# A one-core vision block: GpSimd's weight low parts later and in halves, second values sooner

## The edit

GpSimd's splits of expert 0's weights wait until both groups' normalised rows have their low parts (`s_nlo`). Every one of GpSimd's weight instructions becomes two of half the width, with a semaphore each. ScalarE writes the second group's values one step sooner and its high parts of expert 1's weights in other places: two before the first near rows, one before and one behind the second exponentials. TensorE makes the second group's values before its second scores.

```diff
@@ split_low_w1 (GpSimd) @@
             pool.wait_ge(s_w1hi, e * 2 + 1)
-            nc.gpsimd.tensor_tensor(ws[:, W1L:W1L + F], st[:, 0:F], ws[:, W1H:W1H + F].bitcast(F32),
-                                    ALU.subtract).then_inc(s_w1m, 1)
+            for c, s_done in ((0, s_w1m), (F // 2, s_w1m2)):
+                nc.gpsimd.tensor_tensor(ws[:, W1L + c:W1L + c + F // 2], st[:, c:c + F // 2],
+                                        ws[:, W1H + c:W1H + c + F // 2].bitcast(F32), ALU.subtract).then_inc(s_done, 1)
 
             pool.wait_ge(s_w1m, e + 1)
+            pool.wait_ge(s_w1m2, e + 1)
             pool.wait_ge(s_w1hi, e * 2 + 2)
-            nc.gpsimd.tensor_tensor(ws[REM:P, W1R:W1R + F], st[REM:P, F:2 * F],
-                                    ws[REM:P, W1R:W1R + F].bitcast(F32), ALU.subtract).then_inc(s_w1lo, 1)
+            for c, s_done in ((0, s_w1lo), (F // 2, s_w1lo2)):
+                nc.gpsimd.tensor_tensor(ws[REM:P, W1R + c:W1R + c + F // 2], st[REM:P, F + c:F + c + F // 2],
+                                        ws[REM:P, W1R + c:W1R + c + F // 2].bitcast(F32),
+                                        ALU.subtract).then_inc(s_done, 1)
             pool.wait_ge(s_w1lo, e + 1)
+            pool.wait_ge(s_w1lo2, e + 1)
@@ split_low_w2 (GpSimd) @@
-            nc.gpsimd.tensor_tensor(w2v[:, :, 0:D], st[:, 2 * F:].rearrange("p (c n) -> p c n", c=FC),
-                                    w2v[:, :, D:].bitcast(F32), ALU.subtract).then_inc(s_w2lo, 1)
+            for c, s_done in ((0, s_w2lo), (FC // 2, s_w2lo2)):
+                nc.gpsimd.tensor_tensor(w2v[:, c:c + FC // 2, 0:D],
+                                        st[:, 2 * F + c * D:2 * F + (c + FC // 2) * D].rearrange(
+                                            "p (c n) -> p c n", c=FC // 2),
+                                        w2v[:, c:c + FC // 2, D:].bitcast(F32), ALU.subtract).then_inc(s_done, 1)
@@ GpSimd's program @@
             rstd(0, 1)
+            pool.wait_ge(s_nlo, G)
             split_low_w1(pool, 0, 0)
             split_low_w2(pool, 0, 0)
@@ ScalarE's program @@
             values(0)
+            act.wait_ge(s_emb, G)
+            act.wait_ge(d_stage[1], 16 * STAGE_DMAS)
+            split_high(1, 0)
+            split_high(1, 1)
             near_rows(0)
             transposed_q(1)
             exponentials(0)
+            values(1)
             near_rows(1)
             transposed_p(0)
-            values(1)
+            split_high(1, 2)
             exponentials(1)
+            split_high(1, 3)
             transposed_p(1)
-            act.wait_ge(s_emb, G)
-            act.wait_ge(d_stage[1], 16 * STAGE_DMAS)
-            split_high(1, 0)
             for g in range(G):
...
             nc.scalar.activation(table_in[:], neg_half[:, 0:1], ACT.Gelu)
-            split_high(1, 1)
-            split_high(1, 2)
-            split_high(1, 3)
@@ TensorE's program @@
             transposed_k(1)
+            values(2)
+            values(3)
+            strided_scores(1)
+            near_by_heads(1)
             repeated_v(0)
             repeated_v(1)
-            strided_scores(1)
-            near_by_heads(1)
             transposed_p(0)
-            values(2)
-            values(3)
             near_scores(1)
```

More of the change, by code:

```diff
@@ L247, in vit_tower @@
         s_mm1, s_gelu, s_ghi, s_glo, s_mm2 = (sem(n) for n in ("s_mm1", "s_gelu", "s_ghi", "s_glo", "s_mm2"))
-        s_w1hi, s_w2hi, s_w1m, s_w1lo, s_w2lo = (
-            sem(n) for n in ("s_w1hi", "s_w2hi", "s_w1m", "s_w1lo", "s_w2lo"))
+        s_w1hi, s_w2hi, s_w1m, s_w1lo, s_w2lo, s_w1m2, s_w1lo2, s_w2lo2 = (
+            sem(n) for n in ("s_w1hi", "s_w2hi", "s_w1m", "s_w1lo", "s_w2lo", "s_w1m2", "s_w1lo2", "s_w2lo2"))
         s_evl, s_acc, s_dve = (sem(n) for n in ("s_evl", "s_acc", "s_dve"))
@@ L434, in _ @@
                     sp.wait_ge(s_w1lo, i * 2 + slot - 1)
+                    sp.wait_ge(s_w1lo2, i * 2 + slot - 1)
                     sp.wait_ge(s_w2lo, i * 2 + slot - 1)
+                    sp.wait_ge(s_w2lo2, i * 2 + slot - 1)
                     load_expert(sp, i * 2 + slot, slot)
@@ L1123, in layer1 @@
                     pe.wait_ge(s_w1m, i * 2 + j // FC + 1)
+                    pe.wait_ge(s_w1m2, i * 2 + j // FC + 1)
                     pe.wait_ge(s_w1lo, i * 2 + j // FC + 1)
+                    pe.wait_ge(s_w1lo2, i * 2 + j // FC + 1)
                 triple(ps[:, HPB[j % 4], :], lambda a: n2t[:, a, :],
@@ L1133, in layer2 @@
                     pe.wait_ge(s_w2lo, i * 2 + slot + 1)
+                    pe.wait_ge(s_w2lo2, i * 2 + slot + 1)
                 pe.wait_ge(s_glo, i * (2 * FC) + j + 1)
@@ L1146, in _ @@
             pe.wait_ge(s_w1m, 1)
+            pe.wait_ge(s_w1m2, 1)
             pe.wait_ge(s_w1lo, 1)
+            pe.wait_ge(s_w1lo2, 1)
             transposes(0, n2, s_n, lambda t: TT + t + 1, N2B, s_n2t, s_ndup)
@@ L1199, in steps @@
                             pe.wait_ge(s_w2lo, E)
+                            pe.wait_ge(s_w2lo2, E)
                         if j < 2 * FC - 2:
```

## The computation

```python
def reference(x, ...):
    h = _L0_tok_ref(x, ln_gamma, ln_beta, w, b)          # shifted patches, LayerNorm, projection to 192
    h = h + _L0_attn_ref(_layernorm(h), qkv_w, qkv_b, out_w, out_b)
    h = h + _L0_ffn_ref(_layernorm(h), router_w, w1, b1, w2, b2)
    return h

def _L0_attn_ref(x, qkv_w, qkv_b, out_w, out_b):         # 12 heads of 16, S = 64
    q, k, v = split(x @ qkv_w.T + qkv_b)
    attn = where(mask, q @ k.T * 16 ** -0.5, -inf)       # causal keys j % 8 == 0, and j == i, j == i - 1
    return (softmax(attn) @ v) @ out_w.T + out_b

def _L0_ffn_ref(x, router_w, w1, b1, w2, b2):            # 8 experts, the 2 largest logits of each token
    for e in range(8):
        h = gelu(flat @ w1[e] + b1[e])                   # 192 -> 768
        out = out + w_e * (h @ w2[e] + b2[e])            # 768 -> 192
    return out
```

## Where the time went without the edit

| what | value |
|---|---|
| median of 3 runs | 201.43 us (200.71 to 201.55) |
| the profiled execution's own time | 201.66 us |
| its span in the trace | 199.9 us |
| PE busy | 178.9 us (89%) |
| DVE busy | 142.8 us (71%) |
| ACT busy | 115.4 us (58%) |
| POOL busy | 77.6 us (39%) |
| chain that ended last | PE 69%, DVE 11%, issue 6%, DMA 5%, ACT 3%, POOL 2% |

### Its profile

The page is one execution under the profiler, slowest core; times in us unless marked ns, Lnnn a source line. Parts: engine busy times, 40 slices in busy tenths (PEclk is TensorE's granted clock), DMA queues, the critical chain, the costliest instruction groups (busy, mean ns, idle before and its releaser), DMA issues.

```text
span 199.9 us, 3458 instructions
## 1 busy us (share of the span) xinstructions
PE 178.9 (89%) x1136; PEld 154.3 (77%) x1136; DVE 142.8 (71%) x319; ACT 115.4 (58%) x206; POOL 77.6 (39%) x102
## 2 busy tenths in 40 slices
PE   0599999985798987698999999999999999999994
PEld 0489749954566845577899999989989999989894
DVE  5487994498908638449976976878869869778753
ACT  2485753741221428456569579677596696785540
POOL 7873001125805051187034546266245344462000
PEclk9999999999859999999999999999999999999999
DMA  6999999100010177002700280450630810000002
GB/s 123 223 303 298 260 225 227 29 0 2 0 39 3 31 260 183 3 0 69 208 3 0 65 210 0 135 141 2 183 93 2 239 34 2 0 3 0 0 0 79
DMA packets 14691, 18.38 MB, mean 92 GB/s; under 512 B 2435, under 2 KB 10744, under 8 KB 14678
## 3 DMA queue, kind: packets, MB, share of 16 engines
q1 hardware_dynamic: 14134, 18.19, 34.3%
q10 hardware_dynamic: 544, 0.03, 0.2%
HBM read 17.44 MB, written 0.39 MB: 89 GB/s over the span
## 4 chain that ended last, share of the span: by engine, by line
PE 69%; DVE 11%; issue 6%; DMA 5%; ACT 3%; POOL 2%; SPq 2%; DVEq 0%; POOLq 0%; ACTq 0%
PE ps L371 30%; PE ps L1140 16%; PE ps L1142 7%; DMA early<-in_x 4%; DVE big_r L1215 3%; PE ps L826 2%; PE ps L1002 2%; PE ps L1184 1%; PE ps L1183 1%; DVE merge L1286 1%; PE ps L1182 1%; DVE norm L1393 1%; PE ps L939 1%; PE ps L828 1%; DMA shifted<-shifted 1%
## 5 line engine op out<-in xcount | busy, mean ns | idle before, releaser
L371 PE MATMUL ps<-big_r,wsplit 128*128 128x512 f32 (+1 forms) x255 | 62.8, 383 | 0.0
L1140 PE MATMUL ps<-wsplit,big_r 128*128 128x384 f32 x168 | 49.7, 355 | 0.7 <-DVE big_r L1215 0.7
L751 ACT ACTIVATE early<-ps,b1t 128x512 f32<-128x512 f32 x48 | 32.8, 683 | 29.8 <-PE ps L371 29.8
L1215 DVE TENSOR_TENSOR big_r<-early,big_r 128x512 fp32r<-128x512 f32 x48 | 38.4, 802 | 16.1 <-ACT big_r L333 15.6
L371 PEld LDWEIGHTS ps<-big_r,wsplit 128*128 128x128 f32 x255 | 43.1, 188 | 6.4
L1142 PE MATMUL ps<-wsplit,big_r 128*128 128x192 f32 x168 | 42.1, 250 | 0.0
L1140 PEld LDWEIGHTS ps<-wsplit,big_r 128*128 128x128 f32 x168 | 31.5, 188 | 3.0 <-DVE big_r L1215 0.9
L1142 PEld LDWEIGHTS ps<-wsplit,big_r 128*128 128x128 f32 x168 | 32.0, 190 | 1.3
L333 ACT ACTIVATE big_r<-early 128x512 fp32r<-128x512 f32 x48 | 30.3, 632 | 1.5
L1550 DVE SCALAR_TENSOR_TENSOR merge<-sq,gates,merge 128x192 f32<-128x192 f32 x32 | 26.9, 864 | 0.0
L1574 DVE SCALAR_TENSOR_TENSOR t_a<-ps,gates,merge 128x192 f32<-128x192 f32 x28 | 10.3, 412 | 6.3 <-PE ps L1142 6.3
(11 more groups left out here) (227 smaller groups left out, 290.3 us busy)
## 6 DMA issues: line engine op xcount, KB each, us to landing
stage<-in_L_ffn_w SPq DMA_DIRECT2D x4, 576.0 KB, 6.1
early<-in_L_ffn_w SPq DMA_DIRECT2D x4, 576.0 KB, 5.8
shifted<-in_L_tok_w SPq DMA_DIRECT2D x6, 288.0 KB, 9.6
early<-in_x SPq DMA_DIRECT2D x3, 512.0 KB, 7.0
stage<-in_L_ffn_w SPq DMA_DIRECT2D x4, 384.0 KB, 4.0
stage<-in_L_ffn_w SPq DMA_DIRECT2D x8, 192.0 KB, 4.9
early<-in_L_ffn_w SPq DMA_DIRECT2D x4, 384.0 KB, 3.2
early<-in_L_ffn_w SPq DMA_DIRECT2D x8, 192.0 KB, 3.8
```

Of the source, the lines that this page charges most:

```text
L371: mm = nc.tensor.matmul(dst, lhs, rhs, start=(first and n == 0), stop=(last and n == 4))
L751: nc.scalar.activation(gf[:, j % NG], ps[:, HPB[j % 4], :], ACT.Gelu, bias=b1t[:, bass.ds(k, 1)]).then_inc(s_gelu, 1)
L1140: nc.tensor.matmul(ps[:, AB[t], 0:2 * D], g_hi[:, j % NG, tok], w2c, start=(f == 0), stop=False)
L1215: return nc.vector.tensor_tensor(o, a, b, op)
```

## On the chip

Change in run time: -4.0%.

The changed kernel takes 193.82 us (median of 4, 192.03 to 196.26), the kernel before 201.49 us (median of 4): a ratio of 0.960 (95% interval 0.951 to 0.970), 7.7 us less. The profiled execution of the changed kernel took 196.26 us and is the longest of its four; it reached the first group's normalisation 1.87 us later than the one of before, ahead of anything that the change touches, and its clock fell once behind the new orders. Its span is 194.5 us, against 199.9.

The account below looks back on a forecast made before the run. Short waits between the first LayerNorm and first expert, where no engine is full, were taken to set the time: 3.0 + 2.0 + 0.9 + 1.3 + 0.5 - 0.4 = 7.3, so 201.4 - 7.3 = 194.1 us, range 191.8 to 197.4.

Parts of the forecast that it names:

- VectorE behind GpSimd: Second group's two normalisations, 3.73 us beside GpSimd's weight part: starting GpSimd's low parts behind the normalised rows' frees 3.0 us.
- The clock: TensorE from about 53.5 to 60 us: without the idle stretch its clock should hold, gaining 2.0 of 3.4 us lost.
- Second values sooner: Second group's GpSimd products stop waiting for the shifted-values copy: 2.0 us, less 1.1 for value products before second scores, 0.9.
- ScalarE's copies: Three weight copies leave the stretch at 78.20 us, where they held up the last columns: 1.3 us.
- Halves: First expert: VectorE's 3.76 us behind one GpSimd weight part stalled TensorE 0.7 us; half-width instructions give 0.5 us.
- Costs: Extra GpSimd instructions and ScalarE's two copies ahead of the near rows cost 0.4 us.
- The rival of the forecast: Thinned TensorE work drops the clock elsewhere, old slow stretch kept, ScalarE's copies delay near rows: 203.5 us; chance slower 0.03.
- the two terms for the orders: Second group's products freed from the shifted-values copy, 0.9 us, and ScalarE's weight copies moved off the last columns, 1.3 us.

## Looking back

### Why the prediction was right

The forecast was 194.1 us, from six terms; the kernel takes 193.8. The main cause of the gain is one stop ahead of the first scores of attention. VectorE's two normalisations of the second group stood 3.7 us behind GpSimd's weight instructions, TensorE ran dry, as the window of the kernel before shows (its first engine number is TensorE's busy time), and its clock fell to 0.50.

```profile
48.00:50.00 2.00, 0.33 (x4) 0.09 (x2) 2.00 (x2) 0.19 (x2) 1.92 (x2) 1.00 0.02 4
```

With nothing changed but a later start of GpSimd's low parts, the kernel took 195.84 us, and the first maxima of attention came 6.05 us sooner; the whole change brings the end of the span 7.27 us sooner, both measured from the first group's normalisation. The lengths of stretches below come from one profiled execution of each kernel. "Key blocks" is VectorE's first step behind the second group's normalisations, "first maxima" its maxima of the first group's scores, and "second outputs" its sums of the second group's attention products.

- **VectorE behind GpSimd, forecast 3.0 us, measured 3.07.** The step was that VectorE's normalisations wait for GpSimd's weight instructions. The pair took 0.67 us instead of 3.73, and the key blocks came 3.07 us sooner. An operation that reads PSUM did not wait: VectorE's two key-block instructions behind them took 0.72 us beside GpSimd's parts before the change, and 0.73 us after it with GpSimd idle. The forecast put it as every VectorE operation that works only in SBUF, and that is too wide: in the kernel before, four searches of maxima (MAX8) from SBUF to SBUF took 0.37 us in all beside a GpSimd weight instruction.

```profile
87.49 1.83 POOL L320 TENSOR_TENSOR wsplit<-early,wsplit 64x768 fp32r<-64x768 f32 x1
...
88.84 0.37 DVE L1522 MAX8 top<-lg 128x8 f32<-128x8 f32 x4
```

  The Trainium skill, "SBUF — State Buffer", section "SBUF: two separate sides", says that the two engines share a port pair by an exclusive lock, held for a whole instruction by whoever starts first; on VectorE's side, operations in a two-port mode or with two inputs in SBUF take part. By that rule a halved GpSimd instruction lets VectorE in twice as often, and the trace agrees: with halves at the old place the pair took 2.01 us.
- **The clock, forecast 2.0 us, measured 2.98.** The step was that the clock falls behind TensorE's idle stretch and holds without it. For this stretch that was right, and the term was too small. Before, 8.52 us passed from the key blocks to the first maxima, at a clock of 0.50 (1.2 GHz) for most of it, and 5.54 after, at 1.00 (2.4 GHz). Of 3.4 us of lost clock in those slices I took off 1.4 for waits on other engines; only 0.4 were lost to them, and TensorE counted as busy throughout the slices. With the idle time filled by 15 unread matmuls and everything else as before, the same stretch took 5.55 us, and the kernel 199.51 us (ratio 0.987, interval 0.976 to 0.998). The Trainium skill, "TensorE: Matmul & The Clock Gate", section "What's actually happening", says that how busy TensorE has recently been sets its clock; that run agrees. That the clock would then hold everywhere was not borne out: it fell later on in some runs, as told below.
- **Second values sooner, forecast 2.0 - 1.1 = 0.9 us, measured 0.96.** The step was that GpSimd's products of the second group no longer wait for the copy of the shifted values, less the two value products that TensorE now makes first. From the first maxima to the first rows of the second LayerNorm, the changed kernel with whole-width instructions, whose clock stayed at 1.00, took 16.65 us; the kernel before with the idle time filled, which has the old orders, took 17.61. The parts are 0.70 us lost ahead of the maxima of the second group, against 1.1 in the forecast; 2.30 us won up to the second outputs, against 2.0; and 0.64 us lost again, 0.56 of it because VectorE then waits for TensorE's first projection. The forecast did not have this last part, so that the term as a whole came out right is luck.
- **ScalarE's copies, forecast 1.3 us, measured 0.78.** The step was that ScalarE's three copies of weights no longer hold up the last columns of the second LayerNorm. From the first rows of the second LayerNorm to the router 3.84 us pass at full clock (changed kernel with whole widths), against 4.62 before. ScalarE now writes the last columns at once, but TensorE has not come to them. The changed kernel's timeline:

```profile
73.42 1.33 PE L380 MATMUL ps<-wat,big_r 128*128 128x192 f32 x10 [0.63 <-DVE big_r L1233]
...
73.98 0.55 ACT L342 ACTIVATE norm<-norm 128x64 f32<-128x64 f32 x2
74.59 0.88 PE L1030 MATMUL ps<-wat 128*128 128x512 f32 x3
...
75.31 0.60 PE L951 MATMUL ps<-band,norm 128*128 128x128 f32 x4
```

  The columns are there at 74.5 us; the second projection and the three matmuls that keep TensorE busy hold its transposes until 75.3. The term took the wait of one engine and did not ask where the next one stood.
- **Halves, forecast 0.5 us, measured 0.5** beside the late start, but spread otherwise: 0.33 in the first expert, where the forecast had it all, and 0.18 behind it, where it had none. With late parts, new orders and whole widths the kernel took 193.25 us, so the times themselves do not show it.
- **Costs, forecast 0.4 us, measured none.** ScalarE's two copies ahead of the near rows (the scores of each token with its own and the previous key) did not delay the first group's scores: from the key blocks to the first maxima the kernel with late parts alone and the one with the new orders as well both take 5.54 us. GpSimd's extra instructions raised its busy time from 77.6 to 81.7 us, but the second outputs came 24.14 us behind the first normalisation with halves and 24.15 with whole widths. TensorE's busy time is 178.9 us in both profiles.

At full clock the terms are 3.07 + 2.98 + 0.96 + 0.78 + 0.50 = 8.3 us, 1.0 more than the forecast's 7.3. The profiled execution of the changed kernel shows 7.27, as its clock fell to 0.61 on average between 68 and 72 us; from the first maxima to the second LayerNorm it took 0.96 us more than the kernel with whole widths. The rival of the forecast, a fall of the clock elsewhere, thus did come in this execution, without the old slow stretch and at a third of its cost. The clock term was too small by 1.0 us, the term for ScalarE's copies too large by 0.5, and the costs of 0.4 did not come; these errors and the later fall of the clock offset each other, so that the forecast lies within 0.3 us of the time is in part luck.

What the prediction did not see is that the parts of the change overlap. It credited the halves with the first expert only. Without the late start the halves alone took the kernel to 197.46 us, and halves with the new orders to 193.86 us, the time of the full change. With the new orders alone it took 200.38 us (ratio 1.004, interval 0.997 to 1.011), and its trace ends only 0.34 us sooner, where the two terms for the orders give 1.7 us at full clock. In that execution the clock stood at 0.50 for about 10.2 us instead of 6.9, over the work that the orders had moved forward.

What lets the clock fall in the later stretch stays open. It fell at about 65.7 us in the kernel with late parts alone and at 68.9 us in the changed one, where TensorE was busy in the microseconds just before. In none of the five runs with late parts alone did the clock hold throughout (mean 0.965 to 0.982). With the new orders as well and whole widths it held in all four (1.00, median 193.25 us), and in the changed kernel in two of four. The stretches of late parts alone and of the whole-width kernel differ by 4.74 us at the end of the span, and only 1.7 of these are the two terms of the orders; the rest is the later slow stretch. So the orders may also be what keeps the clock up there, but no run separates that from chance.

### What to carry to other kernels

A short elementwise operation that takes many times its usual time beside a GpSimd instruction is a stop to look for; moving the GpSimd work out of that moment took it away here (0.67 us for the pair), and cutting the work into halves shortened it (2.01 us instead of 3.73). Beside the new orders, either way gave the same time within its spread. Count such a stop twice when matmuls follow: here 3.07 us for its own length and 2.98 for the slower clock behind it. Orders that feed TensorE sooner showed their worth here only where the clock held, and a wait taken from one engine is worth what the next engine's own queue leaves of it.

### What the runs showed of the hardware

VectorE gets in between two GpSimd instructions that follow each other at once. With the low parts cut into halves of 1.0 us at their old place, the two normalisations came out one per half, in 2.01 us. The cut costs GpSimd time: two halves of the first layer's low part take 1.96 to 2.00 us together, and one whole instruction takes 1.80 to 1.85. In the first expert the second layer's two halves took 3.50 us beside VectorE's subtractions, the whole one 3.09.

The same program does not always get the same clock. With halves at the old place and the new orders, one execution had a stretch at 0.50 (196.41 us; its trace shows the normalisations taking 2.01 us and TensorE mostly idle from 47 to 48.6 us ahead of it), and three had a mean clock of 1.00 (193.1 to 194.5 us). No trace was kept of those three, so that they had the same idle stretch is an inference from the program, which is the same.
